# A hybrid attention and mixture-of-experts kernel: two levels of the block scan copied by ScalarE, set-up work spread over other engines, the row loop written out, another order of steps

## Chip, cores and metric

One core of a Trainium2 chip runs the whole kernel. The metric is the device time of one execution in microseconds (us). Engines: TensorE (PE in the rows, its weight loads PEld), VectorE (DVE), ScalarE (ACT), GpSimd (POOL), SyncE (SP), which only issues the transfers.

## The reference, cut to what matters

```
x = x + attn_a(layernorm(x)); x = x + ffn(layernorm(x)); x = x + attn_b(layernorm(x)); x = x + ffn(layernorm(x))
# x: 4 rows of (512, 128) float32
attn_a: q, k, v, g = four mixes of x with its neighbour, each @ W.T
        q = exp(rmsnorm(q)); k = exp(rmsnorm(k)); w = exp(-exp(time_decay))      # per channel, 4 heads of 32
        step: A = w * A + k v^T ; z = w * z + k ; S = q A                        # scan over the 512 positions
        out = (sigmoid(g) * S / sum(q * z)) @ Wo.T
attn_b: 16 heads, kernel of the second-order expansion of exp: (1 + 0.25 q k)^2-like scores, causal, times v, rms norm, @ Wo.T
ffn:    8 experts of 128 -> 256 -> 128, all computed, the best 2 of the softmax of the gate kept
```

## The kernel before, in words

A row is one of the four (512, 128) slices; it is cut into CH = 4 chunks of 128 positions. Each row passes through attention a ("a_" steps), the experts ("f_"), attention b ("b_") and the experts again; "m_" and "n_" steps are the layer norms ahead of a and b. Every engine runs the same written list of steps, ORDER, and does its part of each step, waiting on semaphores. The list is put together from phases: "first" (attention a of row 0, and the set-up steps "s_"), then a loop of two passes over "a1_f0", "b0_f1", "b1_g0", and "a0_g1" in the first pass or "g1" in the second. A phase interleaves two or three rows' steps by a string of digits, TURNS. The passes are a hardware loop (Fori) whose last phase is chosen by a hardware If and Else; waits inside it compare with values that depend on the loop's register. The executed order in time is: first, 0 to 56 us; a of row 1 with the experts of row 0, 56 to 116; b of row 0; b of row 1; a of row 2 with the experts of row 1, 288 to 346; then the loop's second pass; the last 47 us are "g1", the second experts of row 3 alone.

Attention a avoids the scan: within a chunk the decay products are formed by levels. For level j (LEVELS, blocks of 2^(j+1) positions) `a_q`/`a_qp` and `a_klev` multiply queries and keys by powers of w (wpow, wrev), `a_lev` multiplies them on TensorE for two levels at a time into banks 0 to 3, and `a_cp` copies the result into pmat, by `copy_predicated` with the mask lmask, on VectorE. pmat is zeroed by `a_zero` (GpSimd, L532) and shares its memory (pbuf) with scores of attention b. Lags 0 to 3 are done apart (`a_prod`, `a_r`, `a_lag`, `a_ylag`). `a_y` multiplies pmat with v, `a_att` and `a_out` end the row.

The start of attention a: `a_mix` (VectorE, L1094, L1098) forms the four mixed inputs, `a_proj` projects them (L774, L777, L780); ScalarE squares q and k chunk by chunk with a summing output (L638) into ssq; `a_norm` (GpSimd, L537, L539) takes the root; `a_scale` (VectorE L1102, L1104, L1107, ScalarE L648) scales; `a_qkT` transposes (L754) and takes exp (L653, L655). In the experts, `f_tile` is the first product (L759 to L761, each weight in a high and a low part), L683 the relu on ScalarE, `f_moe` the second product (L888), the gated scaling (L1273, VectorE) and the sum (L593, GpSimd). `f_stats`, `f_xhat`, `f_xT`, `f_logits`, `f_choose`, `f_gT` precede the first expert: norm, transpose, gate.

Set-up: `s_set` (VectorE L1001 to L1026, constants), `s_mask` (GpSimd, masks), `s_w` (ScalarE, high parts of weights: L617 is w1's), `s_pow` (VectorE L1037 to L1045, powers of w by doubling), `s_lo0` (VectorE L1051, w1's low part, 128 x 2048), `s_lm` (L1032), `s_split` (GpSimd, L509 to L515, attention b's weights).

## Time and profile before

| what | value |
|---|---|
| median of 3 runs | 632.0 us (631.86 to 638.78) |
| the profiled execution's own time | 632.03 us |
| its span, first to last instruction | 630.3 us |
| mean granted TensorE clock | 0.951 of full speed |
| busy: TensorE, VectorE, ScalarE, GpSimd | 544.7, 400.2, 272.0, 222.4 us |

The span is what the rows of the trace cover; 1.7 us of the execution's time lie outside it. A busy time is summed over an engine's instructions; an engine that is idle is waiting for another one or for its own instruction stream ("issue").

### The profile page before, as it was taken

The page shows a single profiled execution, that of the slowest core. Times are in us where ns is not written, and L with a number is a line of the kernel's source. Part 1 is how long each engine was busy: PE and PEld are TensorE (multiplying, and loading weights), DVE is VectorE, ACT ScalarE, POOL GpSimd, SP SyncE. Part 2 cuts the span into 40 slices and gives each one's busy share as a digit, 9 for nine tenths or more (in the row PEclk, how much of TensorE's full clock was granted, in tenths as well). Part 3 has the DMA queues.
Part 4 walks back from the last instruction along what each step waited for, and adds up shares of the span by engine and source line. Part 5 has one row for each costly group of instructions (what it writes and reads, how often), then busy time and mean ns, then how long its engine had stood idle before and what let it go on. Part 6 is the DMA issues. An engine that isn't in the chain of part 4 may idle for free.

```text
span 630.3 us, 12884 instructions
## 1 busy us (share of the span) xinstructions
PE 544.7 (86%) x4352; PEld 414.1 (66%) x4352; DVE 400.2 (63%) x1047; ACT 272.0 (43%) x629; POOL 222.4 (35%) x209
## 2 busy tenths in 40 slices
PE   2676799899998899996998499799998989999496
PEld 1455588676657676675787379667665867658285
DVE  6887756864657745577758583884467774556421
ACT  2501531377652666614430343056763366661132
POOL 5647446102244003363174315501325201335023
PEclk9857999899999999999799689999999999999699
DMA  8000000000000000001000100000000000000000
GB/s 289 16 1 2 2 1 2 1 1 2 1 3 1 1 1 2 1 2 35 1 1 10 32 2 1 3 0 3 1 2 2 2 0 2 1 2 19 2 1 17
DMA packets 6665, 7.32 MB, mean 12 GB/s; under 512 B 696, under 2 KB 5824, under 8 KB 6336
## 3 DMA queue, kind: packets, MB, share of 16 engines
q1 hardware_dynamic: 6592, 6.38, 3.1%
q8 instruction: 42, 0.69, 0.5%
q14 instruction: 31, 0.25, 0.1%
HBM read 5.33 MB, written 1.05 MB: 10 GB/s over the span
## 4 chain that ended last, share of the span: by engine, by line
PE 60%; DVE 17%; issue 13%; ACT 4%; POOL 4%; DVEq 0%; ACTq 0%; POOLq 0%
PE banks L888 14%; PE banks L944 11%; PE banks L759 7%; PE banks L760 5%; PE banks L761 5%; PE banks L929 4%; PE banks L971 4%; DVE xhat L1088 2%; PE banks L822 2%; PE banks L754 2%; POOL x L593 1%; DVE big L1351 1%; ACT big L716 1%; PE banks L953 1%; DVE st L1073 1%
## 5 line engine op out<-in xcount | busy, mean ns | idle before, releaser
L888 PE MATMUL banks<-w,big 128*128 128x128 f32 x1024 | 126.5, 277 | 1.2 <-DVE big L1273 1.2
L888 PEld LDWEIGHTS banks<-w,big 128*128 128x128 f32 x1024 | 121.4, 192 | 7.5 <-issue 3.6
L683 ACT ACTIVATE big<-banks,cols 128x512 f32<-128x512 f32 x128 | 85.0, 701 | 71.1 <-PE banks L761 70.9
L593 POOL TENSOR_TENSOR x<-x,big 128x512 f32<-128x512 f32 x32 | 41.4, 1292 | 183.2 <-DVE x L1264 129.3
L593 POOL TENSOR_TENSOR x<-x,part 128x512 f32<-128x512 f32 x28 | 36.4, 1300 | 79.2 <-DVE part L1273 79.0
L759 PE MATMUL banks<-fxh,w1h 128*128 128x512 f32 x128 | 58.6, 458 | 0.9 <-ACT big L683 0.5
L944 PE MATMUL banks<-big 128*64 128x512 f32 (+3 forms) x384 | 57.0, 439 | 0.1
L598 POOL TENSOR_TENSOR rr<-ssv,mhalf 128x16 f32<-128x16 f32 x16 | 46.7, 2916 | 26.1 <-DVE ssv L1334 26.1
L1326 DVE TENSOR_TENSOR big<-banks,vpre 128x512 f32<-128x512 f32 x32 | 22.1, 690 | 47.1 <-PE banks L944 47.1
L760 PE MATMUL banks<-fxl,w1h 128*128 128x512 f32 x128 | 51.2, 400 | 0.0
L761 PE MATMUL banks<-fxh,w1l 128*128 128x512 f32 x128 | 50.9, 398 | 0.0
L716 ACT ACTIVATE big<-banks 128x512 f32<-128x512 f32 (+1 forms) x96 | 45.2, 550 | 11.9 <-PE banks L929 11.9
L944 PEld LDWEIGHTS banks<-big 128*64 128x64 f32 x384 | 25.6, 136 | 33.4 <-issue 28.4
L725 ACT ACTIVATE big<-big 128x512 f32<-128x512 f32 x32 | 20.2, 631 | 61.5 <-DVE big L1326 61.5
L1319 DVE SCALAR_TENSOR_TENSOR big<-big,causal 128x512 f32<-128x512 f32 x48 | 37.6, 835 | 11.7 <-ACT big L719 11.7
L1273 DVE TENSOR_TENSOR big<-banks,gate 128x512 f32<-128x512 f32 x32 | 21.9, 684 | 35.8 <-PE banks L888 35.8
L929 PE MATMUL banks<-bigr 32*128 32x128 f32 (+3 forms) x512 | 32.7, 349 | 6.3 <-ACT big L716 2.2
L1273 DVE TENSOR_TENSOR part<-banks,gate 128x512 f32<-128x512 f32 x32 | 21.9, 686 | 25.4 <-PE banks L888 25.4
L754 PE MATMUL banks<-ident,xhat 128*128 128x128 f32 x68 | 12.7, 316 | 25.0 <-DVE xhat L1088 24.8
L759 PEld LDWEIGHTS banks<-fxh,w1h 128*128 128x128 f32 x128 | 24.8, 193 | 13.5 <-issue 7.3
L971 PE MATMUL banks<-wbo,big 128*128 128x128 f32 x256 | 32.4, 278 | 0.2
L971 PEld LDWEIGHTS banks<-wbo,big 128*128 128x128 f32 x256 | 30.1, 191 | 2.4 <-issue 1.6
(228 smaller groups left out, 1064.6 us busy)
## 6 DMA issues: line engine op xcount, KB each, us to landing
x<-in_x SPq DMA_DIRECT2D x4, 256.0 KB, 4.4
big<-in_w1L SPq DMA_DIRECT2D x1, 1024.0 KB, 6.4
w<-in_w2L SPq DMA_DIRECT2D x1, 1024.0 KB, 10.1
result<-xout SPq DMA_DIRECT2D x4, 256.0 KB, 2.3
big<-in_WbvT SPq DMA_DIRECT2D x1, 512.0 KB
wbo<-in_WboT SPq DMA_DIRECT2D x1, 512.0 KB
xn<-in_x SPq DMA_DIRECT2D x2, 256.0 KB, 10.2
wa_all<-in_WaT SPq DMA_DIRECT2D x1, 320.0 KB, 4.0
```

Of the source, the lines that this page charges most:

```text
L593: pool.tensor_tensor(y[:, :, :], x[:, :, :], part[n % 2], ALU.add).then_inc(k.gives("f_acc"), 1)
L598: pool.tensor_tensor(rr[:, :, :], ssv[:, :, :], mhalf[:, :].rearrange("p (c a) -> p c a", a=2), ALU.pow)\
L683: act.activation(hbuf[:, i % HBUF, :], bank_of(use)[:, :], ACT.Relu, bias=b1c[:, i:i + 1]).then_inc(drained(use), 1)
L716: act.activation(scores(h, r), bank_of(use)[:, 0:T - r * P], ACT.Square, bias=1.0, scale=0.25).then_inc(drained(use), 1)
L759: mm(o, lhs[0], rhs[0], start=start, stop=False)
L760: mm(o, lhs[0], rhs[1], start=False, stop=False)
L761: return mm(o, lhs[1], rhs[0], start=False, stop=stop)
L888: ins = mm(bank_of(use)[:, cs(c)], hbuf[:, i % HBUF, cs(c)], w2[:, i, :], start=(i == 2 * n), stop=(i > 2 * n))
L929: ins = mm(bank_of(use)[:, at:at + T - j * P], kk[rows, g % 2, cs(j)], q[rows, g % 2, j * P:T], start=not last, stop=bool(last))
L944: ins = mm(bank_of(use)[DB * u:DB * u + DB, j * P:T], vv[:, j, h * DB:(h + 1) * DB], scores(h, j), start=(j == 0), stop=(j == CH - 1))
L971: ins = mm(bank_of("b_o")[:, cs(c)], ysb[:, p, cs(c)], wbo[:, p, :], start=(p == 0 and c == 0), stop=(p == NPAIR - 1 and c == CH - 1))
L1273: tt(part[n % 2], chunks(bank_of(use)[:, :]), gate[:, :, n:n + 1].broadcast_to([P, CH, C]), ALU.mult).then_inc(drained(use), 1)
```

## The change

- LEVELS becomes (5, 6, 2, 3, 4). The two widest levels come first; their blocks are copied as plain rectangles by three ScalarE operations (two of 32 partitions x 512 elements, one of 64 x 1024), without mask. VectorE keeps `copy_predicated` for levels 2, 3, 4. The second pair of levels on TensorE waits for ScalarE's semaphore a_levp.
- The squares of q and of k are one ScalarE operation each (128 x 512), and VectorE sums them by a `tensor_reduce` each, in a new part of `a_proj`.
- The powers of w come from two ScalarE Exp operations over ramps that VectorE prepares in `s_set`; VectorE's doubling chain goes.
- w1's low part (128 x 2048) is made by GpSimd; the first f_tile waits for it.
- The loop and its If are written out in Python: the same phases, constant waits, no branches.
- STEPS_A, STEPS_S and every TURNS string change: among other things `s_set` moves from the start to behind `a_proj`, `m_stats` of row 0 comes first, `s_w0` and `s_lo0` come ahead of `a_mix`; `a_zero` moves from behind `a_scale` to behind `a_z0`; `s_split` moves from after `a_y` to before `a_r1`; `a_qp2`, `a_prod3`, `a_lag0` come later, `a_y` ahead of `a_gr`, `n_stats` ahead of `a_cp4`.
- Small memsets of `tick` and `unread` that stood between waits go.

```diff
-LEVELS = range(2, 7)
+LEVELS = (5, 6, 2, 3, 4)
+PLAIN = 2
 LN_EPS, Q_EPS, RMS_EPS = 1e-5, 1e-8, 1e-5
 LAG_AT = [0, 512, 896, 1152, 1280]
 
 
 STEPS_M, STEPS_N = ["m_stats", "m_xhat", "m_xT"], ["n_stats", "n_xhat", "n_xT"]
-STEPS_A = ["a_mix", "a_proj", "a_norm", "a_scale", "a_zero", "a_qkT", "a_kst", "a_ks", "a_q0", "a_qp2", "a_q1", "a_klev0",
-           "a_klev1", "a_z0", "a_u", "a_prod0", "a_lev0", "a_state", "a_cp0", "a_cp1", "a_r0", "a_prod1", "a_klev2", "a_prod2",
-           "a_lag0", "a_qp3", "a_qst", "a_qp4", "a_prod3", "a_z1", "a_klev3", "a_klev4", "a_lev2", "a_r1", "a_cp2", "a_lag1",
-           "a_cp3", "a_ylag1", "a_r2", "a_lag2", "a_ylag2", "a_lev4", "a_den", "a_cp4", "a_ylag3", "a_rden", "a_gr", "a_y",
+STEPS_A = ["a_mix", "a_proj", "a_norm", "a_scale", "a_qkT", "a_q0", "a_kst", "a_q1", "a_klev0", "a_ks", "a_klev1", "a_lev0",
+           "a_prod0", "a_prod1", "a_u", "a_z0", "a_zero", "a_klev2", "a_cp0", "a_z1", "a_qp2", "a_prod2", "a_cp1", "a_state",
+           "a_klev3", "a_qp3", "a_klev4", "a_qst", "a_r0", "a_prod3", "a_lev2", "a_lag0", "a_qp4", "a_r1", "a_cp2", "a_lag1",
+           "a_cp3", "a_ylag1", "a_r2", "a_lev4", "a_lag2", "a_ylag2", "a_ylag3", "a_den", "a_cp4", "a_rden", "a_y", "a_gr",
...
-STEPS_S = ["s_set", "s_mask", "s_w0", "s_pow", "s_w1", "s_lm", "s_lo0", "s_w2", "s_lo2", "s_split", "s_end"]
+STEPS_S = ["s_w0", "s_mask", "s_lo0", "s_set", "s_pow", "s_w1", "s_lm", "s_w2", "s_lo2", "s_split", "s_end"]
...
-            with eng.Fori(0, B // 2) as it:
+            for it in range(B // 2):
...
-                with eng.If(it < B // 2 - 1):
-                    before = dict(k.runs)
+                if it < B // 2 - 1:
                     slot(ORDER["a0_g1"], True)
-                with eng.Else():
-                    k.runs = before
+                else:
...
+            def s_lo(i):
+
+                if i == 0:
+                    pool.wait_ge(S("w_hi"), 1)
+                    pool.tensor_tensor(w1l[:, :, :], w1in, f32(w1h[:, :, :]), ALU.subtract).then_inc(S("w1_split"), 1)
...
+            def s_pow():
+
+                act.wait_ge(S("ramps"), 1)
+                act.activation(wpow[:, :], down[:, :], ACT.Exp, scale=decay[:, 0:1]).then_inc(S("powers"), 1)
+                act.activation(wrev[:, :], up[:, :], ACT.Exp, scale=decay[:, 0:1]).then_inc(S("powers"), 1)
...
-                    for c in range(CH):
-                        act.activation(squares[:, (i * CH + c) * P:(i * CH + c + 1) * P], bank_of(f"a_{n}")[:, cs(c)], ACT.Square,
-                                       accum_out=ssq[:, i * CH + c:i * CH + c + 1]).then_inc(k.gives("a_ssq"), 1)
+                    act.activation(squares[:, i * T:(i + 1) * T], bank_of(f"a_{n}")[:, :], ACT.Square).then_inc(k.gives("a_sq"), 1)
...
+            def a_cp(i):
+
+                if i >= PLAIN:
+                    return
+                if i == 0:
+                    act.wait_ge(S("a_pmat"), k.at("a_pmat", 1))
+                act.wait_ge(S("a_levf"), k.at("a_levf", 2 * HA))
+                n = 2 ** LEVELS[i]
+                blocks = P // (2 * n)
+                for b in range(blocks):
+                    r = slice(2 * n * b, 2 * n * b + n)
+                    d = banks[r, 0:HA, i % 2 * HALF:(i % 2 + 1) * HALF].rearrange("p h (c b n) -> p h c b n", b=blocks, n=n)[:, :, :, b, :]
+                    ins = act.activation(pmat[r, :, :, 2 * n * b + n:2 * n * (b + 1)], d, ACT.Copy)
+                ins.then_inc(k.gives("a_levp"), 1)
...
+                elif i == PLAIN:
+                    pe.wait_ge(S("a_levp"), k.at("a_levp", PLAIN))
                 else:
-                    pe.wait_ge(S("a_levd"), k.at("a_levd", i))
+                    pe.wait_ge(S("a_levd"), k.at("a_levd", i - PLAIN))
...
+                if k.it == 0 and i == 0:
+                    pe.wait_ge(S("w1_split"), 1)
...
-                dve.memset(wpow[:, 0:1], 1.0)
-                settled(dve.memset(wrev[:, P:P + 1], 1.0))
+                dve.memset(ones[:, :], 1.0)
+                settled(dve.memset(minus[:, :], -1.0))
+                settled(dve.tensor_tensor_scan(down[:, :], ones[:, :], minus[:, :], 1.0, ALU.mult, ALU.add))
+                ts(up[:, :], down[:, :], -1.0, -float(P), ALU.mult, ALU.add).then_inc(S("ramps"), 1)
...
-            def s_pow():
-                dve.wait_ge(S("w"), 1)
-                copy(wpow[:, 1:2], decay[:, 1:2])
-                settled(copy(wrev[:, P - 1:P], decay[:, 1:2]))
-                n = 1
-                while n < P:
-                    w = wpow[:, n:n + 1]
-                    ts(wpow[:, n + 1:2 * n + 1], wpow[:, 1:n + 1], w, None, ALU.mult)
-                    settled(ts(wrev[:, P - 2 * n:P - n], wrev[:, P - n:P], w, None, ALU.mult))
-                    n *= 2
-                dve.memset(tick[:, :], 0.0).then_inc(S("powers"), 1)
...
-                    tt(w1l[:, :, :], w1in, f32(w1h[:, :, :]), ALU.subtract)
-                else:
...
+            def a_proj():
+                for i in range(2):
+                    dve.wait_ge(S("a_sq"), k.at("a_sq", i + 1))
+                    dve.tensor_reduce(ssq[:, i * CH:(i + 1) * CH], chunks(squares[:, i * T:(i + 1) * T]), AX_X, ALU.add).then_inc(k.gives("a_ssq"), 1)
...
+                if i < PLAIN:
+                    return
+                if i == PLAIN:
                     dve.wait_ge(S("a_pmat"), k.at("a_pmat", 1))
                 else:
-
-                    dve.wait_ge(S("a_levd"), k.at("a_levd", i))
-                dve.memset(unread[:, i % 2 * 2:i % 2 * 2 + 1], 0.0)
+                    dve.wait_ge(S("a_levd"), k.at("a_levd", i - PLAIN))
                 dve.wait_ge(S("a_levf"), k.at("a_levf", HA * min(i - i % 2 + 2, len(LEVELS))))
-                dve.memset(unread[:, i % 2 * 2 + 1:i % 2 * 2 + 2], 0.0)
                 n = 2 ** LEVELS[i]
-                m = lmask[:, i, :].rearrange("p (b n) -> p b n", n=n).unsqueeze(1).broadcast_to([P, HA, CH * 64 // n, n])
```

In the new order the first steps of phase "first" are: m_stats, m_xhat, m_xT, s_w0, s_mask, s_lo0, a_mix, a_proj, s_set, s_pow, s_w1, a_norm, a_scale, s_lm, m_stats (row 1), a_qkT, a_q0, m_xhat (row 1), s_w2, a_kst, a_q1, a_klev0, a_ks, a_klev1, a_lev0, a_prod0, a_prod1, s_lo2, a_u, a_z0, a_zero, a_klev2, a_cp0, a_z1, a_qp2, a_prod2, a_cp1, a_state, a_klev3, a_qp3, m_xT (row 1), a_klev4, a_qst, a_r0, a_prod3, a_lev2. In "a0_g1" GpSimd and VectorE now do the expert's f_stats and f_xhat ahead of a_norm and a_scale.

## Rows read from the trace of the kernel before

**Rows 1.** The page, busy time of each engine over the span.
```profile
PE 544.7 (86%) x4352; PEld 414.1 (66%) x4352; DVE 400.2 (63%) x1047; ACT 272.0 (43%) x629; POOL 222.4 (35%) x209
```

**Rows 2.** Windows: stretch, length, busy us of PE, PEld, DVE, ACT, POOL, granted clock, DMA.
```profile
30.00:56.00 26.00, 18.16 (x221) 13.58 (x220) 22.10 (x41) 0.60 (x1) 15.68 (x14) 0.68 0.01 2
...
207.00:288.00 81.00, 77.79 (x608) 55.22 (x607) 49.76 (x120) 44.38 (x104) 24.21 (x16) 1.00 0.03 8
```

**Rows 3.** Timeline, GpSimd and VectorE side by side: start us, us, engine, line, operation.
```profile
20.32 1.81 POOL L532 MEMSET pbuf<- 128x2048 f32 x1
20.41 1.74 DVE L1102 TENSOR_SCALAR nrme<-nrm 128x8 f32<-128x8 f32 x1 [1.98 <-POOL nrm L539]
...
98.17 1.42 POOL L593 TENSOR_TENSOR x<-x,part 128x512 f32<-128x512 f32 x1 [1.89 <-DVE part L1273]
98.36 1.78 DVE L1124 TENSOR_TENSOR big<-big 128x512 f32<-128x512 f32 x1
```

**Rows 4.** Timeline at the loop's edges: into row 3, and into the Else.
```profile
348.41 2.74 DVE L1098 SCALAR_TENSOR_TENSOR big<-big,cols,xTs 128x512 f32<-128x512 f32 x4
352.21 5.22 PE L774 MATMUL banks<-wa_all,big 128*128 128x128 f32 x24 [5.58 <-issue]
...
582.87 0.69 DVE L1355 TENSOR_TENSOR x<-x,banks 128x512 f32<-128x512 f32 x1 [1.25 <-PE banks L971]
586.28 0.87 DVE L1073 BATCH_NORM_STATS2 st<-x 128x6 f32<-128x128 f32 x4 [2.72 <-issue]
```

**Rows 5.** Timeline at the start, up to the scaling of q.
```profile
1.19 0.17 DVE L1001 MEMSET headsum<- 128x128 f32 x1
...
6.10 0.86 DVE L1073 BATCH_NORM_STATS2 st<-x 128x6 f32<-128x128 f32 x4
...
11.70 1.90 ACT L617 ACTIVATE w1h<-big 128x2048 fp32r<-128x2048 f32 x1
...
12.56 2.77 DVE L1098 SCALAR_TENSOR_TENSOR big<-big,cols,xTs 128x512 f32<-128x512 f32 x4
...
17.20 0.28 ACT L638 ACTIVATE big<-banks 128x128 f32<-128x128 f32 x1 [0.56 <-PE banks L774]
...
22.42 1.13 DVE L1107 TENSOR_SCALAR big<-banks,rn 128x128 f32<-128x128 f32 x4
```

**Rows 6.** The tile x in the first 9 us: its two transfers.
```profile
DMA to landing us min/median/max: 3.0/4.8/6.7
```

**Rows 7.** Groups by shape over the span: busy us, mean ns of one, idle before.
```profile
L1102 DVE TENSOR_SCALAR nrme<-nrm 128x8 f32<-128x8 f32 x4 | 5.7, 1422 | 10.0 <-POOL nrm L539 10.0
L509 POOL TENSOR_TENSOR wbvl<-big,wbvh 128x1024 fp32r<-128x1024 f32 x1 | 2.4, 2365 | 0.0
L1278 DVE TENSOR_REDUCE xsum<-banks 128x4 f32<-128x512 f32 x4 | 2.7, 680 | 0.0
L683 ACT ACTIVATE big<-banks,cols 128x512 f32<-128x512 f32 x128 | 85.0, 701 | 71.1 <-PE banks L761 70.9
```

**Rows 8.** Timeline of "first": both pairs of levels, and its last operation.
```profile
30.12 3.69 PE L822 MATMUL banks<-big,klev 32*128 32x64 f32 x64
...
40.05 3.69 PE L822 MATMUL banks<-big 32*128 32x64 f32 x64 [1.14 <-DVE pbuf L1174]
...
55.42 0.69 DVE L1203 TENSOR_TENSOR x<-x,banks 128x512 f32<-128x512 f32 x1 [1.42 <-PE banks L851]
```

**Rows 9.** Timeline of GpSimd in row 2: the mean square of q and k.
```profile
293.91 0.21 POOL L537 TENSOR_TENSOR ms<-ssq,overc 128x8 f32<-128x8 f32 x1 [10.24 <-ACT big L638]
```

**Rows 10.** The chain that ended last, in row 2: start us, us, piece.
```profile
297.44 2.21 DVE xhat L1088 x4
```

**Rows 11.** Timeline at the end of row 1: last expert sum, last copy_predicated.
```profile
106.39 1.27 POOL L593 TENSOR_TENSOR x<-x,part 128x512 f32<-128x512 f32 x1 [3.08 <-DVE part L1273]
...
107.23 1.30 DVE L1174 COPY_PREDICATED pbuf<-lmask,banks 128x1024 f32<-128x1024 uint8 x1 [0.28 <-issue]
```

**Rows 12.** Timeline of TensorE in attention b: an expert's second product.
```profile
182.89 2.05 PE L888 MATMUL banks<-w,big 128*128 128x128 f32 x16 [0.17 <-DVE big L1273]
```

61 lines of the change are left out of this document (31 added, 30 removed).

## The prediction, made before the changed kernel was run

> **What bounds the kernel now.** Read the page's busy times first: TensorE is busy 544.7 of 630.3 us [rows 1], so the kernel is near its bound, and only what leaves TensorE idle or slow can be won. The windows say where that is. A row of attention b, which has an expert phase woven in, leaves TensorE 3.2 us idle of 81 [rows 2]; the three like it 2.9, 3.1 and 3.4 (their rows repeat this one). Engines that are relieved in there give nothing. "First" is different: from 30 to 56 us TensorE is busy 18.2 us of 26 at a clock of 0.68, VectorE 22.1 [rows 2]; there VectorE's own work and the chain of dependent steps set the time. The other open places are the start of attention a in rows 1, 2 and 3, and the edges of the loop. So I read the timeline at these places and ask of each edit whether it lies there.
>
> **The loop's edges.** At the jump back VectorE's first mixed input is ready at 348.41 + 0.7 = 349.1, but TensorE starts L774 only at 352.21, after "issue" [rows 4]: 3.1 us in which TensorE waited for its instructions, and 0.3 more on VectorE ahead of L1094, 3.4 in all. Into the Else, VectorE ends L1355 at 583.56 and starts L1073 at 586.28, idle 2.72 for "issue" [rows 4]: 2.7 us, and all else of g1 hangs on that step. The first If, not jumped, shows nothing of this kind. Straight code has no jump; within a pass 292 us run without such a gap, so I take -3.4 and -2.7 = **-6.1**. The bounds are 0 (a stall at another place) and -6.1. Behind those sentences stands the Trainium skill, "Runtime: NRT & Kernel Launch", section "Instruction fetch mechanics": prefetch is sequential and a taken branch outside the window waits for a fetch. That agrees with the gaps of 5.58 and 2.72, and it would give the same -6.1.
>
> **The zeroing of pmat.** At the start of a row `a_scale`'s first step L1102 takes 1.74 us for 128 x 8 elements and ends with GpSimd's memset L532, which began just before it [rows 3]. Its four times sum to 5.7 us [rows 7]: three of 1.74 to 1.89 and one of 0.17, in row 2, where the memset comes after it. The new order zeroes behind a_z0, where TensorE has expert work. So rows 1 and 3 gain 1.6 each (row 0 is costed below). Added there: the squares. ScalarE's 8 small operations become two of some 0.6 to 0.7 (the relu of that shape takes 0.70 [rows 7]), plus one reduce of 0.68 [rows 7] on VectorE behind the second. For k that is 0.6 + 0.7 = 1.3 in place of 1.15, +0.15 a row. VectorE now stands in a_proj waiting for ScalarE, and f_xhat is queued behind it; TensorE still has a_v and a_g to do, so this is hidden. Dropping a_qp2 from ahead of a_klev0 brings the first pair of levels forward by about 0.15. Rows 1 and 3: 2 x -1.6 = **-3.2**; bounds -2.5 and -4.
>
> **Row 2.** There VectorE does f_stats and GpSimd its part ahead of a_norm. In the row of before, a_norm starts at 293.91 [rows 9] and the expert's xhat runs from 297.44 for 2.21 us, to 299.65, held by the memset [rows 10]. New: the second reduce ends at about 293.8, f_stats takes 1.2, GpSimd's root 1.3, xhat 1.1: 297.4, that is 2.2 earlier, and the gate and the first expert behind it likewise. Against it a_norm starts 2.4 late (296.3), and the transposes of q and k come at 300 in place of 297.6; the first levels are then ready at about 304, while they are multiplied at 308.5 in the trace of before, so this is covered by expert tiles. **-2.2**; bounds +1 (the late a_norm shows) and -3.
>
> **"First", up to the scaling of q.** Three moves. (1) m_stats comes first: x is issued at 0.8 and lands 3.0 later [rows 6], at 3.8, while L1073 starts at 6.10, so 2.3 us are freed, and k's bank, squared from 17.20 [rows 5], would be full at 14.9. (2) `s_set` now runs on VectorE behind a_proj and ahead of a_scale: 6.10 - 1.19 = 4.9 us [rows 5], and 0.9 more for two memsets, a scan of 129 and a ramp, 5.8 in all. 14.9 + 1.3 + 5.8 = 22.0, and two small steps give 22.4 for L1107, which is where it starts now, 22.42 [rows 5]: the gain of (1), of the missing powers chain (3.1 us) and of the missing memset stall is spent on s_set. (3) w1's low part goes to GpSimd: twice L509's 2.37 [rows 7] = 4.7 us for 128 x 2048. Its high part is ready at 11.70 + 1.90 - 2.3 = 11.3 [rows 5], while VectorE is in the four operations of L1098, now from 12.56 - 2.3 = 10.3. L1098 reads two SBUF inputs. L1124, which does so too, took 1.78 us where GpSimd's 1.42 us addition was under way and ended 0.55 after it [rows 3]; an addition of that size on VectorE else takes 0.69 (L1203 [rows 8]). So I expect GpSimd to get its turn after L1098's second operation, at 11.7, and the other two to stand until 16.4 and end at 17.9. Both reduces follow (19.3), s_set (25.1), and L1107 starts at 25.5: **+3.1**. The lower bound, GpSimd's turn coming only after the fourth, is 0: it would end at 17.8, and the root would be ready at 19.7, behind s_set's cover. The Trainium skill, "SBUF — State Buffer", section "Who interferes with whom", says that a VectorE instruction with two SBUF inputs and a GpSimd instruction that reads SBUF exclude each other for a whole instruction, whichever starts first; the trace agrees (1.78 against 0.69). By a sharing of bandwidth instead the sum would be near the lower bound.
>
> **"First", from there to its end.** From L1107 to the first pair of levels stays 7.6 us (30.12 - 22.42 [rows 5, 8]): VectorE has less, GpSimd serves row 1's statistics first. Between the two pairs lie 9.9 us now [rows 8], of which VectorE's xhat, w1's low part (2.8) and two copy_predicated (2.5) set most. New: ScalarE copies in three operations, 0.6 + 0.6 + 1.1 = 2.3 us, GpSimd's four level products and the zeroing take 5 to 6.5, and TensorE puts a_u, a transpose and a_r0 between, 4.2 us at its slow clock behind 3.7 of levels: 7.8 us. That is -2.1, and a_qp2 gone from before it -0.2. After the second pair three copy_predicated are left as before; the tail is 15.4 us to L1203 at 55.42 [rows 8], less 0.3 for s_split, which now runs on GpSimd earlier (8.6 us, ahead of a_ylag1, which it would make late by up to 1 us if it is slowed). Together **-2.6**. With the hold "first" comes to 3.1 - 2.6 = **+0.5**, without it -2.6.
>
> **ScalarE's copies in rows 1 to 3.** 2.3 us a row, between relus. ScalarE waits 71 us for TensorE ahead of the relus [rows 7], which covers them; without the cover one relu would be up to 1.2 us late. VectorE's 2 x 1.3 us a row [rows 11] go from a stretch where TensorE is the bound: nothing.
>
> **Ends of rows 1 and 3.** n_stats now stands ahead of a_cp4 on VectorE, and it waits for the last expert sum, which ends at 107.66, while a_cp4 starts at 107.23 [rows 11]. The copy starts after n_stats' 1.1 us, and some of that would have been spent later anyway: +0.6 each, **+1.2**; bounds 0 and +3.
>
> **Other interleaving in attention b.** The same work in another order; idle of 12.6 us in four rows is all there is to win. I take 0, bounds -5 and +5.
>
> **Sum.** Against the profiled execution's 632.03 (the median is 632.0): -6.1 - 3.2 - 2.2 + 0.5 + 1.2 = -9.8, 622.2 us, 1.6% faster. A measurement of this kernel tells about 2%, 12.6 us, from no change.
>
> **Rivals.** (A) The hold of L1098 doesn't happen: -2.6 in place of +0.5, 619.1, just over 2% faster. For it speaks that L1098 already stands in a queue when GpSimd asks; against it rows 3. Chance 0.18. (B) The new orders also fill half of attention b's idle time, -6.3: 615.9. Nothing in rows of before says which half. Chance 0.17. (C) The straight code pays its stalls elsewhere: the 6.1 don't come, 628.3. Against it: no gap within the long body. Chance 0.09. (D) Slower: in attention b an expert's product L888 of 2.05 us stands between scores and their use and covers ScalarE's and VectorE's work there [rows 12]. The new order draws experts together (two tiles side by side, then none). If two such covers a b row are lost, 8 x 2.05 = 16.4, the time is 638.6; it decides from five lost on (9.8 / 2.05 = 4.8). Against it: most gaps still have a tile or an expert. Chance 0.07. Forecast: 0.49.
>
> **Range and chances.** The forecast's own bounds, not all at once, are 617 to 628. The range takes in A, most of B and C: 613.5 to 629.5. Faster by over 2%: A, B and a little of the forecast's lower side, 0.36; within 2%: 0.57; slower by over 2%: most of D, 0.07.
>
> **What the profile would show.** L774 of row 3 starting 0.1 us after L1098's first; L1073 of the last phase right behind L1355; L1102 at 0.2 us in four rows; in "first" the third operation of L1098 of some 5 us beside a GpSimd operation of 4.7 us, s_set's memsets between 19 and 25, L1107 near 25.5, the second levels 18 us after 22.4; L1203 of row 0 near 56. Attention b's idle near 3 us a row. Wrong it would be if s_set were shorter or found time elsewhere, if GpSimd took longer over w1, or if attention b's idle moved by more than 5 us.

## The result and the profile after

The changed kernel takes 630.5 us (median of 20 runs, 627.1 to 634.1) against 633.9 for the kernel before on the same chips (20 runs, 631.5 to 638.9): a ratio of 0.9935, 95% interval 0.9907 to 0.9964. It is faster by 0.6%, where 1.6% were forecast, and 622.2 us is missed by 8.3; 1.9 of that is the base, as the forecast started from 632.0 and not from 633.9. It also lies 1.0 us above the range's upper end of 629.5. Its profiled execution took 631.24 us, span 629.4. The ratios leave out executions more than 1.5% above their kernel's fastest and the medians don't, which matters for t1 alone, whose ratio lies below what its median suggests.

First the page's busy times, then windows: the middle of the first slot and one row of attention b, in the columns of [rows 2]; these two answer to [rows 1, 2].

```profile
PE 552.8 (88%) x4352; PEld 420.0 (67%) x4352; DVE 391.6 (62%) x963; ACT 277.2 (44%) x586; POOL 221.3 (35%) x203
```

```profile
30.00:56.00 26.00, 21.18 (x189) 15.59 (x189) 22.33 (x25) 3.45 (x6) 20.87 (x18) 0.50 0.01 2
212.00:293.00 81.00, 77.49 (x608) 55.36 (x607) 47.79 (x117) 44.42 (x104) 24.25 (x16) 1.00 0.03 8
```

TensorE does the same 4352 matmuls but is busy 8.1 us longer, and 5.9 of these lie ahead of row 1's difference (35.9 busy, 30.0 before). The windows show it: from 30 to 56 us its granted clock is 0.50 (the lower of its two levels, 1.2 GHz, throughout) where it was 0.68. In attention b it is as busy as before and idle 3.5 us of 81.

The timeline of VectorE and TensorE at the loop's old edges, which answers to [rows 4]:

```profile
353.28 0.69 DVE L1107 TENSOR_TENSOR big<-xTs 128x512 f32<-128x512 f32 x1 [0.78 <-ACT xTs L641]
354.82 4.57 PE L797 MATMUL banks<-wa_all,big 128*128 128x128 f32 x24 [2.20 <-DVE big L1111]
...
585.31 0.69 DVE L1376 TENSOR_TENSOR x<-x,banks 128x512 f32<-128x512 f32 x1 [1.55 <-PE banks L998]
586.03 0.87 DVE L1087 BATCH_NORM_STATS2 st<-x 128x6 f32<-128x128 f32 x4
```

Both gaps are gone: TensorE follows the difference by 1.5 us (4.5 before) and the statistics follow the sum at once (2.7 idle before).

The timeline of the first slot, VectorE, GpSimd and TensorE, which answers to [rows 5, 8]:

```profile
10.20 7.00 DVE L1111 SCALAR_TENSOR_TENSOR big<-big,cols,xTs 128x512 f32<-128x512 f32 x4
11.32 4.67 POOL L509 TENSOR_TENSOR w1l<-big,w1h 128x2048 fp32r<-128x2048 f32 x1 [1.97 <-ACT w1h L627]
18.37 0.17 DVE L1028 MEMSET headsum<- 128x128 f32 x1
24.58 1.13 DVE L1125 TENSOR_SCALAR big<-banks,rn 128x128 f32<-128x128 f32 x4
29.56 4.06 DVE L1101 TENSOR_SCALAR xhat<-x,mv,rstd 128x128 f32<-128x128 f32 x4 [1.19 <-POOL rstd L529]
33.53 0.82 DVE L1154 TENSOR_TENSOR big<-big,wpow 128x256 f32<-128x256 f32 x1
34.50 1.98 PE L847 MATMUL banks<-big,klev 32*128 32x64 f32 x32 [1.23 <-DVE big L1154]
41.45 2.08 PE L817 MATMUL banks<-big,headsum 128*128 128x512 f32 x2 [2.54 <-DVE big L1203]
43.46 3.69 PE L847 MATMUL banks<-big 32*128 32x64 f32 x64
50.96 1.99 PE L847 MATMUL banks<-big 32*128 32x64 f32 x32
...
60.93 0.69 DVE L1225 TENSOR_TENSOR x<-x,banks 128x512 f32<-128x512 f32 x1 [1.25 <-PE banks L876]
```

The four mixes take 7.00 us beside GpSimd's low part of w1 (2.77 before, [rows 5]); the set-up follows, and q is scaled at 24.58. The first pair of levels starts at 31.29, but its second half waits until 34.50 for q's second product (L1154), which stands behind row 1's x̂ (the normalised x, L1101) on VectorE; ahead of the second pair TensorE waits 2.54 us more for VectorE's L1203. So the second pair starts 18.9 us after the scaling (17.6 before), and the slot's last operation 17.5 after that (15.4 before).

The two profiled executions, cut at VectorE's differences (`xdiff`) and at the output sums of attention b (each from start to start):

| stretch | before | after | change | forecast |
|---|---|---|---|---|
| start to row 1's difference | 56.02 | 61.53 | +5.5 | +0.5 |
| to the first sum of b | 146.65 | 146.14 | -0.5 | -1.6 + 0.6 |
| to the second | 85.66 | 85.73 | +0.1 | 0 |
| to row 3's difference (row 2) | 59.35 | 59.88 | +0.5 | -2.2 |
| to the third sum | 149.53 | 146.30 | -3.2 | -1.6 + 0.6 - 3.4 |
| to the fourth | 85.66 | 85.73 | +0.1 | 0 |
| to the end | 47.43 | 44.09 | -3.3 | -2.7 |
| sum | 630.3 | 629.4 | -0.9 | -9.8 |

So two stretches failed, the first by 5.0 us and row 2 by 2.7; the stretch of row 3 gained 1.2 less than forecast. But the span also moves by itself: the changed kernel's fastest executions (627.1 to 627.4 us) have a granted clock of 0.955 to 0.957, the slowest (634.1) 0.937 to 0.938; the kernel before goes from 631.1 at 0.954 to 639.2 at 0.935. The profile of before was near its fast end, that of after in the middle.

### The profile page after: what moved, and what is told of

Read it like the earlier page. It is cut to its first block and busy times, and to the rows that moved or that the text cites. A ratio compares the mean times of both kernels' runs of the same rounds, so it can differ in the third digit from the quotient of the medians.

```text
span 629.4 us, 11384 instructions
## 1 busy us (share of the span) xinstructions
PE 552.8 (88%) x4352; PEld 420.0 (67%) x4352; DVE 391.6 (62%) x963; ACT 277.2 (44%) x586; POOL 221.3 (35%) x203
## 5 line engine op out<-in xcount | busy, mean ns | idle before, releaser
L706 ACT ACTIVATE big<-banks,cols 128x512 f32<-128x512 f32 x128 | 87.6, 706 | 67.4 <-PE banks L784 67.1
L782 PE MATMUL banks<-fxh,w1h 128*128 128x512 f32 x128 | 60.6, 473 | 1.0 <-ACT big L706 0.9
L598 POOL TENSOR_TENSOR x<-x,part 128x512 f32<-128x512 f32 x28 | 36.1, 1291 | 51.3 <-DVE part L1294 51.3
L1340 DVE SCALAR_TENSOR_TENSOR big<-big,causal 128x512 f32<-128x512 f32 x48 | 32.9, 741 | 17.1 <-ACT big L742 17.1
L527 POOL TENSOR_TENSOR ve<-mv,lneps 128x4 f32<-128x4 f32 x17 | 3.5, 206 | 87.7 <-DVE mv L1091 87.4
L782 PEld LDWEIGHTS banks<-fxh,w1h 128*128 128x128 f32 x128 | 25.0, 196 | 13.3 <-issue 5.5
```

Of the source, the lines that this page charges most:

```text
L598: pool.tensor_tensor(y[:, :, :], x[:, :, :], part[n % 2], ALU.add).then_inc(k.gives("f_acc"), 1)
L706: act.activation(hbuf[:, i % HBUF, :], bank_of(use)[:, :], ACT.Relu, bias=b1c[:, i:i + 1]).then_inc(drained(use), 1)
L782: mm(o, lhs[0], rhs[0], start=start, stop=False)
L1340: stt(d, d, 1.0, m, ALU.add, ALU.mult).then_inc(k.gives("b_diag"), 1)
```

## Experiments

Each kernel ran 5 to 12 times beside the kernel before on one chip, the changed one ("after") 20 times; on these chips the kernel before has medians of 633.0 to 635.4 us, so kernels of different chips are better compared by their ratios. "Slot" is the start of the last operation of the first slot (a slot is the stretch of time of one phase), and the other columns are read from the profile in the same way for all: where q is scaled, where the second pair of level products starts, and the granted clock from 43 to 60 us. That window takes in up to 5 us of the next slot where the first ends early; from 43 to 54 us the clock is 0.84 before, 0.89 in p1, 0.58 in u1, 0.61 in h1, 1.00 in s1, 0.69 in w1 and 0.50 in all others with the new first slot, moves or not.

| kernel | median us | ratio to before (95%) | q scaled | second pair | clock | slot |
|---|---|---|---|---|---|---|
| before | 633.0 to 635.4 | 1 | 22.42 | 40.05 | 0.80 | 55.42 |
| after | 630.5 | 0.9935 (0.9907 to 0.9964) | 24.58 | 43.46 | 0.56 | 60.93 |
| u1 loop only | 627.3 | 0.9910 (0.9874 to 0.9946) | 22.41 | 40.04 | 0.60 | 59.00 |
| z1 loop and clear | 621.5 | 0.9804 (0.9771 to 0.9837) | 20.82 | 40.11 | 0.70 | 58.01 |
| q1 and squares | 626.1 | 0.9874 (0.9838 to 0.9910) | 21.85 | 41.13 | 0.80 | 56.48 |
| x1 all but squares, old order | 622.6 | 0.9808 (0.9774 to 0.9842) | 21.80 | 39.26 | 0.70 | 55.94 |
| p1 operations, old order | 624.0 | 0.9839 (0.9804 to 0.9874) | 21.98 | 39.43 | 0.80 | 54.73 |
| o1 order alone | 636.5 | 1.0029 (1.0000 to 1.0058) | 25.15 | 48.12 | 0.50 | 65.29 |
| h1 old order in first slot | 629.1 | 0.9894 (0.9851 to 0.9938) | 21.71 | 39.19 | 0.60 | 58.15 |
| h3 new order in first slot | 627.2 | 0.9880 (0.9843 to 0.9916) | 24.50 | 43.38 | 0.59 | 60.31 |
| a2 changed, again | 631.8 | 0.9943 (0.9913 to 0.9972) | 24.65 | 43.53 | 0.59 | 60.40 |
| f1 low part later | 630.4 | 0.9929 (0.9898 to 0.9960) | 24.91 | 43.78 | 0.53 | 61.31 |
| t1 set-up alone | 630.5 | 0.9858 (0.9803 to 0.9913) | 24.20 | 43.08 | 0.60 | 60.54 |
| s1 set-up and low part | 625.7 | 0.9868 (0.9824 to 0.9912) | 21.97 | 41.78 | 0.88 | 55.09 |
| s2 four moves | 627.1 | 0.9898 (0.9859 to 0.9937) | 21.96 | 40.90 | 0.60 | 58.77 |
| w1 filled gaps | 628.5 | 0.9930 (0.9899 to 0.9961) | 24.68 | 42.62 | 0.70 | 60.15 |
| r1 norm first | 629.8 | 0.9912 (0.9878 to 0.9947) | 24.76 | 43.64 | 0.58 | 60.69 |
| g1 z1 with filled gaps | 621.5 | 0.9783 (0.9748 to 0.9818) | 20.83 | 38.95 | 0.80 | 54.63 |
| b1 best first slot | 625.2 | 0.9861 (0.9822 to 0.9900) | 21.79 | 40.59 | 0.60 | 58.77 |

**u1, the loop alone.**

```diff
-            with eng.Fori(0, B // 2) as it:
+            for it in range(B // 2):
...
-                with eng.If(it < B // 2 - 1):
-                    before = dict(k.runs)
+                if it < B // 2 - 1:
                     slot(ORDER["a0_g1"], True)
-                with eng.Else():
-                    k.runs = before
+                else:
```

> The kernel before with one edit: its row loop is written out instead of looped on the engines; order and operations stay. If the loop's edges cost what the rows of before show (3.8 us between the end of one step and the start of the next at the first edge against about 0.4 without it, 3.4 us at the second against about 0.7), the span falls by 6.1 us, all of it in two places: L1073/L1107 of row 3 start 3.4 us earlier after the end of attention b than in before, and the last stretch is 2.7 us shorter; the rest moves by under 0.5 us. The rival, that the longer straight code makes the engines stall elsewhere, gives back 3 us or more in stretches away from the edges, and the total gain is then under 3 us.

The fastest execution takes 625.4 us against 631.4, so -6.0; by the ratio -5.7. In the timeline of TensorE and VectorE both edges are shut, as in the changed kernel:

```profile
353.87 5.49 PE L772 MATMUL banks<-wa_all,big 128*128 128x128 f32 x24 [2.20 <-DVE big L1096]
...
584.71 0.69 DVE L1353 TENSOR_TENSOR x<-x,banks 128x512 f32<-128x512 f32 x1 [1.25 <-PE banks L969]
585.43 0.87 DVE L1071 BATCH_NORM_STATS2 st<-x 128x6 f32<-128x128 f32 x4
```

A kernel that gave the 6.1 us back elsewhere would not show this, so rival C is out. The profiled span is only 1.0 us shorter all the same (629.3): the first slot, whose code is as before, ends at 59.00 and not at 55.42, and row 2 takes 1.3 us longer. This comes back below.

**z1, the loop and the clearing of pmat.**

```diff
+moved("first", ("a_zero", 0), ("a_u", 0))
+moved("a1_f0", ("a_zero", 1), ("a_u", 1))
+moved("a0_g1", ("a_zero", 0), ("a_u", 0))
```

> The loop written out as in the kernel beside it, and GpSimd's clearing of pmat moved behind its first two level products, ahead of the states' products, as the changed kernel has it; every other step as before. If what held VectorE at the start of each attention a was that clearing (the squares' and means' chain then ran into it), this kernel is 1.6 us shorter in row 1 and 1.6 us in row 3 than the one with the loop alone, 3 to 5 us in all with row 0. The rival, that VectorE and GpSimd only exchange places and the clearing now holds a later step, gives under 1 us.

It took 5.7 us less than u1, more than both theories had. Row 3 in u1, GpSimd and VectorE:

```profile
359.19 1.64 POOL L537 TENSOR_TENSOR nrm<-ms,phalf 128x8 f32<-128x8 f32 x1
360.86 1.89 DVE L1100 TENSOR_SCALAR nrme<-nrm 128x8 f32<-128x8 f32 x1 [1.33 <-POOL nrm L537]
360.91 1.81 POOL L530 MEMSET pbuf<- 128x2048 f32 x1
```

and the same place in z1:

```profile
353.88 1.64 POOL L548 TENSOR_TENSOR nrm<-ms,phalf 128x8 f32<-128x8 f32 x1
355.55 0.17 DVE L1111 TENSOR_SCALAR nrme<-nrm 128x8 f32<-128x8 f32 x1 [1.33 <-POOL nrm L548]
```

The step falls from 1.89 to 0.17 us, and from the difference to the scaling rows 1 and 3 go from 10.69 to 8.97; to their outputs they gain 2.5 and 1.6 us. In row 0 the scaling comes 1.6 us earlier too, but the second pair of levels starts at 40.11, where u1 has 40.04: the clearing now runs beside x̂, which takes 3.83 us for 2.87.

```profile
27.98 3.83 DVE L1097 TENSOR_SCALAR xhat<-x,mv,rstd 128x128 f32<-128x128 f32 x4
28.51 1.80 POOL L541 MEMSET pbuf<- 128x2048 f32 x1
```

Row 2 takes from its difference to its output 56.93 us before, 58.26 in u1, 56.25 here, and 55.05 and 55.10 in x1 and g1. TensorE is idle for 6.9 to 8.0 us in all five; what differs is its busy time, with the granted clock: 51.3 us at 0.91 in u1, 49.1 at 0.94 before, 48.7 at 0.97 here, 47.1 at 1.00 in x1 and g1. So these rows don't show how much of row 2's gain is the clearing's and how much the execution's.

**q1 and x1, the squares.** q1 is z1 with the squares in their new form; x1 is p1 with them in the old one.

```diff
-                    for c in range(CH):
-                        act.activation(squares[:, (i * CH + c) * P:(i * CH + c + 1) * P], bank_of(f"a_{n}")[:, cs(c)], ACT.Square,
-                                       accum_out=ssq[:, i * CH + c:i * CH + c + 1]).then_inc(k.gives("a_ssq"), 1)
+                    act.activation(squares[:, i * T:(i + 1) * T], bank_of(f"a_{n}")[:, :], ACT.Square).then_inc(k.gives("a_sq"), 1)
```

> The kernel with the loop written out and the clearing moved (621.5 us), and with one edit more: the squares by two ScalarE operations of 512 columns, summed by two reduces of VectorE, at their old place. The prediction priced this at 2.2 us less in row 2 and 1.6 us less in rows 1 and 3 together with the clearing. If the squares were part of that gain, this kernel takes 617 to 620 us. If their gain was the clearing's (which is already in), the handover to VectorE and back, two reduces of 0.6 us in a queue that others fill, costs as much as it saves: 621 to 623 us.

> The new operations in the old order with the clearing moved (624.0 us), but the squares as before: eight ScalarE operations with their own sums and none on VectorE. It differs from the kernel of loop and clearing (621.5) by the wide levels, the powers and w1's low part alone, and from the one at 624.0 by the squares alone. If the squares' two reduces cost what they did alone (626.1 against 621.5), this kernel is 2 to 4 us under 624.0, at 620 to 622. If they are harmless and the squares' kernel was only in a worse clock, this one takes 624 or more, and the 2.5 us over the kernel of loop and clearing are the wide levels' or w1's low part's.

The squares gain nothing: 626.1 against 621.5, above both ranges that were expected, and 624.0 against 622.6. The intervals of the first pair just miss each other, those of the second overlap. In rows 1 and 3 the scaling comes 0.3 later in one row and 0.3 earlier in the other than in z1, in the first slot 1.0 later; that is less than the medians say, and where the rest is isn't settled. In row 2 at one and the same granted clock (0.97) the old squares have 56.25 and 55.56 us (z1, b1), the new ones 56.44 and 56.68 (q1, p1). x1 against z1 says that the wide levels, the powers and w1's low part together cost or bring nothing (0.9808, 0.9804).

**o1 and p1, order against operations.** Both lists of steps and the turns are exchanged as a whole; p1 keeps the three moves of z1.

```diff
-STEPS_A = ["a_mix", "a_proj", "a_norm", "a_scale", "a_zero", "a_qkT", "a_kst", "a_ks", "a_q0", "a_qp2", "a_q1", "a_klev0",
+STEPS_A = ["a_mix", "a_proj", "a_norm", "a_scale", "a_qkT", "a_q0", "a_kst", "a_q1", "a_klev0", "a_ks", "a_klev1", "a_lev0",
...
-STEPS_S = ["s_set", "s_mask", "s_w0", "s_pow", "s_w1", "s_lm", "s_lo0", "s_w2", "s_lo2", "s_split", "s_end"]
+STEPS_S = ["s_w0", "s_mask", "s_lo0", "s_set", "s_pow", "s_w1", "s_lm", "s_w2", "s_lo2", "s_split", "s_end"]
```

> The kernel before with the loop written out and the changed kernel's order of steps in every slot (the clearing of pmat moved among them), but every operation on its old engine and in its old form: wide levels and powers by VectorE, w1's low part by VectorE, eight squares with their own sums. The kernel with the loop and the clearing alone took 621.5 us and the changed one 630.5, so 9 us went into the rest. Theory order: the new order is what costs; this kernel takes 627 us or more. Theory operations: the moved operations (ScalarE's copies of the wide levels with their waits, the hold beside w1's low part, the squares' two more handovers) are what costs, and the new order is harmless; this kernel takes 623 us or less. In between, both share it.

> The changed kernel with its operations as they are, and the old order of steps in every slot, only the clearing of pmat moved as in the kernel of the clearing (ahead of the states' products). It is the other half of the pair. Theory order: 623 us or less. Theory operations: 627 us or more. Its first slot has w1's low part on GpSimd ahead of the third level product, so a step of 4.7 us stands in GpSimd's queue there: up to 3 us of the difference in the first slot would be that.

The order is what costs. On the old operations it makes 636.5 us, though the clearing and the loop are in it; the new operations in the old order take 624.0. The intervals of p1 and of the changed kernel don't meet. Of the 14.5 us between the profiles of o1 and z1, 7.3 lie in the first slot, where o1 has w1's low part on VectorE ahead of the mixes, 3.1 in row 1 and the attention b behind it, 4.2 in row 3 and the one behind it.

**h1 and h3, which slot's order.** h1 is the changed kernel with p1's first slot, h3 is p1 with the changed kernel's:

```diff
+ORDER["first"] = [(n[:-2], int(n[-1])) for n in (
+    "s_set.0 m_stats.0 m_xhat.0 s_mask.0 m_xT.0 s_w0.0 a_mix.0 a_proj.0 s_pow.0 a_norm.0 a_scale.0 s_w1.0 m_stats.1 a_qkT.0 "
...
```

> The changed kernel with the old order of steps in the first slot alone (the clearing of pmat moved); the other slots keep the new order. In the profiles the first slot ended at 60.93 us in the changed kernel and at 54.73 in the kernel with the new operations and the old order everywhere (630.5 and 624.0 us over all). Theory one, the first slot's order is the failed step: this kernel's first slot ends within 1 us of 55 and the run takes 624 to 626 us. Theory two, the order of the later slots costs as well: the first slot ends as said, but rows 1 to 3 keep 1 to 2 us more than with the old order, and the run takes 626 us or more. If the first slot's end at 54.73 was a good clock and not the order, it ends at 58 or later and the run stays at 629 to 631.

> The new operations, the new order in the first slot alone, the old one (with the clearing moved) in the later slots. Old order everywhere took 624.0, old first slot with new later slots 629.1, new everywhere 630.5. Theory one, the first slot's order is the whole loss: 629 to 631. Theory two, the later slots' order costs about 5 us and the first slot's 1.5 to 3: 625.5 to 627, with row 2 (difference to output) at 56.7 us or less where the new order has 57.8, and attention b behind row 1 at 86.4 where it has 88.0.

Old and old take 624.0 us, old then new 629.1, new then old 627.2, new and new 630.5 and 631.8. Both parts cost: by medians 1.4 to 3.2 us for the first slot's order, 3.3 to 5.1 for the later slots'. These ran on different chips; by the ratios it is 2.6 us for the first slot's (both ways) and 3.5 for the later slots', and the intervals of any two neighbours in this chain overlap. h3's row 2 took 57.80 us, where 56.7 or less had been expected. h1's first slot did not end at 55 but at 58.15, with p1's code. TensorE in p1, first its window of 43 to 60 us, then its timeline:

```profile
43.00:60.00 17.00, 11.62 (x108) 9.00 (x105) 14.23 (x29) 1.20 (x2) 10.72 (x7) 0.80 0.00 1
```

```profile
39.43 3.69 PE L858 MATMUL banks<-big 32*128 32x64 f32 x64
46.51 1.12 PE L858 MATMUL banks<-big 32*128 32x64 f32 x32 [0.20 <-DVE pbuf L1208]
53.56 1.13 PE L887 MATMUL banks<-wa_all,big 128*128 128x128 f32 x8 [2.27 <-DVE big L1229]
```

and in h1:

```profile
43.00:60.00 17.00, 11.95 (x90) 8.55 (x90) 11.85 (x17) 0.60 (x1) 10.24 (x7) 0.60 0.00 1
```

```profile
39.19 3.69 PE L854 MATMUL banks<-big 32*128 32x64 f32 x64
46.69 1.99 PE L854 MATMUL banks<-big 32*128 32x64 f32 x32
56.07 2.04 PE L883 MATMUL banks<-wa_all,big 128*128 128x128 f32 x8 [3.17 <-DVE big L1225]
```

The same code runs alike up to 46 us; then TensorE is at the higher level in one execution (32 level matmuls in 1.12 us) and at the lower in the other (1.99). From the second pair to the slot's end that makes 15.30 against 18.96 us. Before and u1 are such a pair too, 15.37 against 18.96. So 3.6 us of this slot are a matter of the execution, and the row of before on which the forecast rested was a favourable one. At like clock the new order is the shorter one in this part: 16.9 to 17.5 us in after, a2, h3, r1, f1, t1 and o1 against 18.96, and 13.3 in s1 at the higher level against 15.3.

**a2, the changed kernel again.** No edit.

> The changed kernel once more, unaltered, beside the three kernels that are run with it. Its first slot ended at 60.93 us with a granted clock of 0.56 from 43 to 60 us. If most of the loss in that slot is the clock's, an execution with 0.7 or more there ends the slot at 57.5 us or earlier; if it is the order's, the slot ends at 60 or later whatever the clock. If this profile shows the same clock again, it tells only that 0.56 is what the new order usually gets. Median 629 to 632 us.

This execution was among its fastest (627.14 us), and its first slot still had a clock of 0.59 and ended at 60.40. In every profile with the new first slot (after, a2, h3, r1, f1, t1, o1) the clock from 43 to 60 us is 0.50 to 0.60 and the slot ends at 60.3 or later; in the seven with the old one (before, u1, z1, q1, x1, p1, h1) it is 0.60 to 0.80 and 54.7 to 59.0. f1, t1 and o1 are not the same code as after; of the variants with more moves, s2 and b1 have 0.60 and s1 0.88.

The later slots of a2, h1, f1 and t1 are one code, and their profiles come from executions of different length. Each column is a stretch in us, from VectorE's difference to the row's output, or from there to the next sum of attention b:

| kernel | span | row 1 | to the first sum of b | row 2 | row 3 | to the third sum |
|---|---|---|---|---|---|---|
| p1 (old later slots) | 621.6 | 57.92 | 86.44 | 56.68 | 59.55 | 87.24 |
| a2 | 625.4 | 57.35 | 86.79 | 57.45 | 58.10 | 86.82 |
| h1 | 629.5 | 58.31 | 87.97 | 57.97 | 60.41 | 87.92 |
| f1 | 632.8 | 59.75 | 87.92 | 58.85 | 58.27 | 88.00 |
| t1 | 632.6 | 60.32 | 87.88 | 58.85 | 58.33 | 88.00 |

Row 1 to its output, first in a2, then in f1, in the columns of [rows 2]:

```profile
61.00:118.35 57.35, 49.85 (x462) 41.81 (x463) 39.27 (x98) 20.17 (x35) 26.06 (x28) 0.97 0.01 1
61.92:121.67 59.75, 53.78 (x461) 45.29 (x462) 39.46 (x99) 20.18 (x35) 26.11 (x28) 0.87 0.00 1
```

TensorE does the same work in both; in f1 it is idle for less time and busy for 3.9 us more, at a clock of 0.87 for 0.97. So what the later slots lose in a slow execution is the clock's, and it lies in rows 1 to 3 and in the stretches behind rows 1 and 3.

**f1, t1 and s1, the hold and the set-up.** All are the changed kernel; s1 has both of these and f1 and t1 one each, f1 with the low part ahead of `a_scale`:

```diff
+moved("first", ("s_set", 0), ("m_stats", 0))
+moved("first", ("s_lo0", 0), ("a_lev0", 0))
```

> The changed kernel with one step moved: GpSimd's 4.7 us subtraction for w1's low part comes behind its norm in the first slot, so it no longer runs beside VectorE's x differences. Theory one, the first row lost its time because VectorE was held for 7.0 us where the operation takes about 2 alone, and because later work followed: the last of the four mixes starts 2.7 to 2.9 us earlier (near 21.7 us instead of 24.58), the first slot ends 2.5 us or more earlier, and the run is 2 to 3 us shorter. Theory two, the first row is slow because TensorE stays at the lower clock level from 26 us on and does so here too: the start moves as said but the stretch from there to the end of the slot keeps its 37 us or grows, and the gain is under 2.5 us. If the hold was not by GpSimd at all, nothing moves at 10 us.

> The changed kernel with the set-up of constants at the start of the first slot and nothing else moved; w1's low part stays on GpSimd beside the mixes. With w1's low part later and the set-up left, nothing was won: the hold went from the mixes to the set-up's scan and the scaling started at 24.9 us. If set-up's place is the path, the scaling now starts at 22.0 to 25.5 us: 22.0 if w1's low part runs while VectorE waits for x, up to 3.3 us more if it still falls on the mixes, which now start at 13.5. The slot's end follows: 55 to 56 in the first case, 58 to 59.5 in the second.

> The changed kernel with two steps of the first slot moved back: the set-up of constants to the start of the slot, where VectorE waits for x anyway, and w1's low part on GpSimd to where VectorE had it, ahead of the first level matmuls. All else of the new order stays. Theory one, set-up and hold are the whole loss of the slot: the scaling of the queries, at 24.58 us in the changed kernel, starts at 22 us, as with the old order, and the slot ends at 55 to 56; the run takes 625 us or so. Theory two, the rest of the new order loses as much (q's second product behind the second row's norm, the states and the split of the b weights at the same time): the scaling starts at 22 but the second pair of levels still follows 18.9 us later and the slot ends at 57 to 58.5.

Neither theory had f1's result: the mixes take 2.74 us again, and q is scaled no earlier. Its timeline, GpSimd and VectorE:

```profile
10.32 2.74 DVE L1120 SCALAR_TENSOR_TENSOR big<-big,cols,xTs 128x512 f32<-128x512 f32 x4
18.15 4.50 POOL L518 TENSOR_TENSOR w1l<-big,w1h 128x2048 fp32r<-128x2048 f32 x1
19.92 3.01 DVE L1054 TENSOR_TENSOR_SCAN down<-ones,minus 128x129 f32<-128x129 f32 x1
24.91 1.13 DVE L1134 TENSOR_SCALAR big<-banks,rn 128x128 f32<-128x128 f32 x4
```

The hold has moved on to the set-up's scan, which takes 3.01 us here and 0.43 in the changed kernel, and ends when GpSimd does. In t1 it falls on the mixes as before:

```profile
13.51 7.01 DVE L1120 SCALAR_TENSOR_TENSOR big<-big,cols,xTs 128x512 f32<-128x512 f32 x4
14.63 4.67 POOL L518 TENSOR_TENSOR w1l<-big,w1h 128x2048 fp32r<-128x2048 f32 x1 [1.97 <-ACT w1h L636]
24.20 1.13 DVE L1134 TENSOR_SCALAR big<-banks,rn 128x128 f32<-128x128 f32 x4
```

Each move alone brings 0.4 us or nothing at the scaling, both together 2.6 (21.97). In s1 the hold falls on row 1's x̂:

```profile
26.94 8.45 DVE L1111 TENSOR_SCALAR xhat<-x,mv,rstd 128x128 f32<-128x128 f32 x4 [1.18 <-POOL rstd L539]
29.06 4.51 POOL L519 TENSOR_TENSOR w1l<-big,w1h 128x2048 fp32r<-128x2048 f32 x1
```

It takes 8.45 us, and ends when the last of GpSimd's operations beside it does, a memset from 33.50 to 35.32. q's second product stands behind it, and the second half of the first pair waits 4.9 us for that, until 35.56. The second pair of levels comes 19.8 us after the scaling, later than the 18.9 of the changed kernel, as theory two had it; the slot's end at 55.09, theory one's number, came with a clock of 0.88. By medians s1 gains 4.8 us on the changed kernel (ratio 0.9868 against 0.9935); the two intervals still meet.

**s2 and b1, the rest of the first slot.** s2 is s1 with two moves more; b1 has s2's first slot with x1's operations and later slots.

```diff
+moved("first", ("s_split", 0), ("a_att", 0))
+moved("first", ("m_xhat", 1), ("a_klev0", 0))
```

> The kernel with set-up and w1's low part moved back (slot's end 55.09 us) and two moves more: GpSimd's split of the b weights at the end of the slot, as before, and VectorE's norm of the second row behind q's second product. Theory: each held VectorE for 2 to 3 us where later work waited. Then the second group of the first level products starts at once behind the first (within 3 us of its start instead of 6.9), the second pair at 34 us or earlier instead of 35.6, and the slot ends at 53.5 to 54.5. If TensorE or GpSimd's level products bound that stretch, the end stays within 0.5 us of 55.1.

> The new operations but the squares as before, the first slot's order of the kernel beside it, and the old order with the clearing moved in the later slots. With the old first slot it took 622.6 us (slot's end 55.94). If the new first slot's order with four moves is 1.5 to 2 us better than the old one, 620.5 to 621 us; if it only equals it, 622.6. The fastest so far took 621.5.

The first group is joined again (64 matmuls in one), but the second pair starts only 0.9 us earlier, at 40.90, and with a clock of 0.60 the slot ends at 58.77 in both, where 53.5 to 54.5 had been expected. However the holds are dealt out in this order, VectorE and GpSimd need about 19 us from the scaling to the second pair; b1 (625.2) is no better than x1 (622.6).

**w1 and g1, the clock.** w1 is the changed kernel, g1 is z1, each with seven more matmuls in the first slot, into a bank that nobody reads:

```diff
+            def warm(n):
+                if k.it is None:
+                    for _ in range(n):
+                        mm(bank[7], ident[:, :], wa_all[:, 0:4, :].rearrange("p c n -> p (c n)"), start=True, stop=True)
...
+                warm(3)
```

(3 behind `a_proj`, 2 behind `a_qkT`, 2 behind `a_u`.)

> The changed kernel with seven 128x512 matmuls added in the first slot, whose output goes to an unused bank: three behind the projections, two behind the transposes of q and k, two behind the states' products, all in gaps in which TensorE waits. Theory two (TensorE's granted clock, 0.50 from 30 to 43 us and 0.59 from 43 to 61 us, is what makes the second half of the first row 2.1 us longer than before's): with TensorE busy in the gaps the clock of 30 to 60 us rises to 0.8 or more, the 32-matmul level products take 1.1 us instead of 2.0, and the first slot ends 1.5 to 3 us earlier. Theory one (order and holds alone): the clock may rise but VectorE and GpSimd set the end, so the slot ends within 0.7 us of where it did, or later by what the added matmuls delay.

> The fastest kernel so far (loop written out, clearing moved: 621.5 us, granted clock 0.956 to 0.963) with the seven matmuls of 128x512 in TensorE's gaps in the first slot. If TensorE's clock there is what makes the executions of one kernel differ, the clock from 30 to 60 us is 0.7 or more in the profile, the first slot ends at 56.5 us or earlier instead of 58.0, and the median is 619 to 620.5 us. If the added matmuls delay as much as the clock gives back (in the changed kernel they brought 0.8 us in the slot), 621 to 622 us.

w1's windows:

```profile
30.00:43.00 13.00, 10.40 (x97) 6.79 (x99) 12.93 (x14) 3.28 (x5) 13.00 (x12) 0.73 0.01 1
43.00:60.00 17.00, 12.68 (x146) 8.98 (x142) 12.17 (x16) 0.00 (x0) 7.95 (x7) 0.70 0.01 1
```

The clock rises from 0.50 and 0.56 to 0.73 and 0.70, but VectorE is busy 12.9 us of 13 and GpSimd all 13 from 30 to 43: the second pair starts 0.8 us earlier and the slot ends 0.8 earlier. After 50 us, where nothing was added, the level product takes 1.99 us again. g1 does better in the slot (54.63 against 58.01) and has the same median as z1; by the ratios it is 0.2% better, with intervals that overlap.

**r1, the norm in row 2.**

```diff
+moved("a0_g1", ("a_norm", 0), ("f_stats", 1))
```

> The changed kernel with one step moved in the slot of the third row: GpSimd's norm of queries and keys ahead of the feed-forward's statistics, as before. In the changed kernel GpSimd took up the norm only after the statistics, and the scaling of the queries started 11.0 us after the end of attention b, 8.0 before. If that move is what ate the gain of row 2, the scaling starts at 9.5 us or earlier after that end, and row 2 (difference to output) takes 56.3 to 56.8 us instead of 57.8; over all 1 to 1.5 us less than the changed kernel. If the row is bound later, by VectorE's queue or the level matmuls, the scaling is earlier and the row's end stays within 0.4 us.

The norm ends 2.5 us earlier in the row than in a2 and q is scaled at 9.67 us after the difference, in a2 at 9.86: VectorE stands in the expert's x̂ first. The output comes at 57.11, in a2 at 57.45. So this move is not it. TensorE's timeline of row 2 in a2 (difference at 291.49) shows what holds the expert's steps:

```profile
300.19 0.66 PE L777 MATMUL banks<-ident,xhat 128*128 128x128 f32 x4 [2.51 <-DVE xhat L1101]
302.63 1.94 PE L777 MATMUL banks<-ident,big 128*128 128x128 f32 x8 [1.78 <-ACT big L656]
304.22 0.78 PE L782 MATMUL banks<-fxh,gwh 128*128 128x512 f32 x1
```

and in x1 (difference at 289.12):

```profile
297.79 1.06 PE L790 MATMUL banks<-ident,big 128*128 128x128 f32 x8 [2.48 <-ACT big L669]
298.70 0.66 PE L790 MATMUL banks<-ident,xhat 128*128 128x128 f32 x4
301.47 0.50 PE L795 MATMUL banks<-fxh,gwh 128*128 128x512 f32 x1 [0.21 <-DVE fxl L1240]
```

In a2 the expert's x̂ is transposed at 8.7 us after the difference, earlier than in x1 (9.6), but the transposes of q and k stand between it and the logits, and they wait for the late scaling (11.1) and run at the lower clock (1.94 us for 1.06). The logits start at 12.7 us after the difference against 12.35 in x1. This is 0.4 of the 2.4 us by which the outputs differ; x1's row was granted 1.00, a2's 0.97. At 0.97 the rows with the new order have 57.11 to 57.48 us (a2, s1, s2, w1, r1) with TensorE idle 8.4 to 8.8 us, those with the old order and the clearing moved 55.56 to 56.68 (z1, q1, p1, b1) with 6.9 to 8.1.

## Why the prediction missed

**The failed step** is "First, from there to its end", forecast at -2.6 us and measured at +3.35 (24.58 to 61.53, where it was 22.42 to 56.02). It is a mis-sized term in two parts. Between scaling and second pair I took 15.3 us from durations of operations laid end to end; measured are 18.9 in the changed kernel and 17.5 with the same operations in the old order (p1, h1, x1). The miss lies between the two pairs: the first came 6.7 us after the scaling (7.6 in the sum), the second 12.2 after the first (7.7 in the sum, 9.9 before). The sum left out that VectorE is held beside GpSimd there: x̂ took 4.06 us where I had given it its own time, q's second product stood behind it, so that the first pair came in two halves 3.2 us apart, and TensorE then waited 2.54 us for L1203 at the end of VectorE's queue. From the second pair to the end I kept 15.1 us, and 17.5 were measured: I had carried TensorE's clock over from one row. p1 and h1 show that this clock alone is worth 3.6 us there; the new order gave back some 1.5 of it.

**The second failed step** is row 2, -2.2 forecast, +0.5 measured. In the profile of after the expert's x̂ ended 9.2 us after the difference (302.08 + 1.12 - 294.00), 1.5 earlier than the 10.7 of before ([rows 10], from a difference at 288.93), where 2.2 had been worked out (2.1 in a2); but I called the late norm covered by expert tiles, and the gate's steps themselves stood behind the transposes of q and k in TensorE's queue: the logits came 12.8 us after the difference where it was 13.4, so 0.6 was left of the 2.2. The gate's transposes were still 0.75 early (20.8, before 21.5), but the second pair of levels came at 41.8 where it was 39.7: six of the experts' second products stand between the two where the old order has five (3.2 us with what belongs to one), and TensorE has no gap there. Behind the second pair two are left instead of three, but this part is only 1.2 us shorter, as TensorE is idle in it for 2.45 us where it was 1.83 (2.41 in a2, 1.77 in z1). From the second pair to the output, before and after, in the columns of [rows 2]:

```profile
328.67:345.86 17.19, 15.36 (x205) 13.40 (x204) 12.25 (x25) 2.10 (x4) 9.40 (x10) 1.00 0.01 3
335.80:351.83 16.03, 13.58 (x189) 11.44 (x188) 13.95 (x29) 1.38 (x2) 8.98 (x11) 1.00 0.01 3
```

So the new order spends an expert early that had covered a-steps at the row's end. From difference to output the row took 57.83 us, and 57.11 to 58.85 in all nine profiles with the new order and the new squares (56.39 in o1, with the old squares), against 56.93 before; the forecast was 54.7. The clearing, with the old order, gave 55.05 to 56.68 in z1, x1, g1, b1, q1 and p1, and 57.80 in h3.

**What held.** The edges: -6.1 forecast, -5.7 by u1's ratio, -6.0 by its fastest run. The clearing in rows 1 and 3: -1.6 forecast at the scaling, -1.72 measured; that the whole of it is worth 5.7 us by medians was more than I gave it, and the profiles put 2.5 and 1.6 us of that into rows 1 and 3, up to their outputs. The hold: the mixes took 7.00 us, and q was scaled 2.2 us late where +3.1 stood. This is what the Trainium skill, "SBUF — State Buffer", section "Who interferes with whom", states for a VectorE instruction with two SBUF inputs beside a GpSimd instruction that reads SBUF; f1 agrees with it, the scan of two inputs taking 3.01 us for 0.43, and by a sharing of bandwidth a 0.43 us scan would not last to GpSimd's end. Ends of rows 1 and 3: +0.6 each forecast; row 1 takes 58.19 us from difference to output against 57.56 in z1, of that size, but rows of one code differ by more (57.35 in a2). ScalarE's copies: nothing, as forecast (x1 against z1). The squares were put at +0.15 us a row; by medians they cost 1.4 (p1 against x1) to 4.6 us (q1 against z1) in all, so this term was too small.

**The rivals.** A is out (7.00 us), B is out (3.5 us idle in a row of b, 3.2 before), C is out (u1), D is out as a mechanism. But what D was built on, that a new interleaving can lose what covers a step, is the kind of thing that happened, in row 2 and not in attention b. The later slots' order costs 3.3 to 5.1 us by medians. For attention b I had put it at 0 with bounds of -5 and +5; at a like clock it is 0.3 us in each of two rows (86.8 us from a's output to the first sum behind it, 86.45 with the old order), and the rest lies in rows 1 to 3 or is the clock's.

**What stays open.** h3 and a2 differ by 4.6 us in their medians and by 0.4 us in their profiled spans (625.0, 625.4), a2's profile being one of its fastest executions. So a large part of the later slots' cost falls in executions with a lower clock. The profiles of h1, f1 and t1 show where, but why the new order gets such executions more often than the old one is not shown. What the squares of q1 cost by its median falls in no profile that was kept, as its own is its fastest execution. And why the clock of the first slot stays low more often with the new order is not shown either; filling TensorE's waits there raised it (w1), but its total of idle time in the slot is no longer than before (25.6 us in after, 26.0 before).

## What to carry to other kernels

Price a reordered stretch by variants that share its operations, not by adding durations: one order's durations already hold the stalls that its neighbours cause, and another order hands them to other steps. Where GpSimd and VectorE exclude each other, moving a long GpSimd operation moves the hold, and it is only gone where VectorE has nothing waiting behind it. Take more than one profile before pricing a stretch in which TensorE waits: the first slot's second half took 15.3 or 19.0 us with one code. Of a change of many parts, run the simplest one or two alone: the loop and one moved clearing gave 621.5 us, 1.3% less than the whole change (0.9804 against 0.9935), and no other part clearly improved on it.

## What the runs showed of the hardware

The same instructions in the same order were granted a clock of 0.80 in one execution and 0.60 in another over 17 us, and the stretch took 15.3 or 19.0 us (p1, h1). Executions of the kernel before went from 631.1 us at a mean granted clock of 0.954 to 639.2 at 0.935. VectorE's x̂, one tile and two scalars for each of four operations, took 2.87 us in the profile of before, 4.06 in the changed kernel, and 8.45 in s1, beside GpSimd's operations from 26.87 to 35.32 us, a subtraction of 4.51 among them; it reads one tile only, so not just operations with two input tiles are held. The same section of the Trainium skill, "SBUF — State Buffer", "Who interferes with whom", counts tensor_scalar among the operations that can take the shared ports, which agrees.
